# A recurrent layer's input projection: seven products of half matrices in place of eight, for the later blocks

### What is the reference?

```python
def cell(h, x):                       # D = 1024, 4 sequences, T = 1024 steps
    gi = x @ W_ih + b_ih              # W_ih: [1024, 3072]
    gh = h @ W_hh + b_hh              # W_hh: [1024, 3072]
    r = sigmoid(i_r + h_r); z = sigmoid(i_z + h_z)
    n = tanh(i_n + r * h_n)
    return (1 - z) * n + z * h
hs = scan(cell, cond, x)              # [4, 1024, 1024]
# then a router with 8 experts, the best 2 of each token, low rank 128:
out = x + sum_e combine[:, e] * (hs @ Wa[e] @ Wb[e])
```

### Which lines change?

For the projections of blocks 2 to 15 (made while blocks 1 to 14 run), the 8 x 24 tiles are grouped in another way. Output columns m and m + 12 make a pair (12 pairs). For a pair, W_ih is a 2 x 2 matrix of halves (two output columns by the lower and upper half of the 1024 inputs), and x a 2 x 2 matrix (input halves by steps 0 to 31 and 32 to 63). Their product is made by seven products of half matrices instead of eight (Strassen's, in Winograd's form), each 4 half tiles: 4 fp32 matmuls of 128 columns. So a block has 12 x 7 x 4 = 336 half tiles where it had 192 tiles of 256 columns. `quarter_schedule` lays them out: 3 in the end group and 2 or 3 in the mid group (2 in 31 steps, 3 in 29), (0, 3) in step 0, (1, 3) in step 1, none in steps 62 and 63.

The sums of W_ih's halves (4 of 128 x 512 a pair) are made once, on VectorE while block 0 runs (`add_w`), and stored to DRAM with the halves themselves (`store_w`, four transfers of 512 KB a pair). While they land, SP waits. Later blocks load halves of 256 KB with 2 KB rows, in three slots (`load_half`). The sums of x (4 of 128 x 512 a block) are made on VectorE in step 0 after part 1 (`add_x`). x is now turned in steps 62 and 63 of the block before, after part 1. The products p1, p2 and p5 are copied out of their bank by ScalarE, p6, p7, p3 and p4 are added by VectorE (p7 with two instructions). A product that ends in the mid group is taken ahead of part 0 (and ScalarE's gates) of that step, one that ends in the end group after part 1 of that step. The seven products use the two banks in turn; a product starts when the one before it in its bank has been taken.

To make room, `r_cand` and `cand_in` share `h_cand`'s buffer, `ranks` lies in `spread`, and the experts' output row `yrow` lies in the buffer of expert weights A, so that `load_a` also waits for the row to be written out.

```diff
+PRODUCTS = ["p1", "p6", "p2", "p5", "p7", "p3", "p4"]
+BANK = [0, 1, 0, 1, 0, 1, 0]
+ADDS = [False, False, True, False, False, True, True]
...
+            def store_w(pair):
+
+                sp.wait_ge(w_sum_ready, 4 * (pair + 1))
+                for s in range(2):
+                    sp.dma_start(wi_dram[(pair + s * NPAIR) * P:(pair + s * NPAIR + 1) * P, :],
+                                 w_i[s].rearrange("p c n -> p (c n)")).then_inc(w_sum_out, DMA)
+                sp.dma_start(ws_dram[pair * P:(pair + 1) * P, 0:2 * HT], wb_x[:, :]).then_inc(w_sum_out, DMA)
+                sp.dma_start(ws_dram[pair * P:(pair + 1) * P, 2 * HT:4 * HT], wa_x).then_inc(w_sum_out, DMA)
+                sp.wait_ge(w_sum_out, (pair + 1) * 4 * DMA)
...
+                if what == "p7":
+                    dve.wait_ge(gi_copied, 3 * pair + 3)
+                    nc.vector.tensor_tensor(stage[1][:, other], bank, stage[1][:, other], ALU.add).then_inc(gi_summed, 1)
+                    dve.wait_ge(gi_summed, 5 * pair + 2)
+                    nc.vector.scalar_tensor_tensor(stage[1][:, other], stage[1][:, other], add[1], partial[:, :],
+                                                   ALU.add, ALU.add).then_inc(gi_summed, 1)
...
+                    if n and not last:
+                        for q in ended_products(PLAN_Q[t][0]):
+                            add_products(n + 1, q)
                     for half in range(2):
                         part(n, t, half)
...
+                    if n + 2 < NB and t >= TB - 2:
+                        for c in range((t - TB + 2) * NC // 2, (t - TB + 3) * NC // 2):
+                            transpose_x(n + 2, c)
+                    if n and not last:
+                        if t == 0:
+                            add_x(n + 1)
+                        for q in ended_products(PLAN_Q[t][1]):
+                            add_products(n + 1, q)
...
+                    if c == 0:
+                        pe.wait_ge(w_half_in[q % WH], ((f - 2) * (NPAIR * NP // WH) + q // WH + 1) * DMA)
...
+                        if pair == 0 and s < 2:
+                            pe.wait_ge(gi_read, 2 * NM)
+                        elif s < 2:
+                            pe.wait_ge(gi_summed, 5 * (pair - 1) + 4 + s)
+                        elif what in ("p5", "p4"):
+                            pe.wait_ge(gi_summed, 5 * pair + (1 if what == "p5" else 2))
+                        else:
+                            pe.wait_ge(gi_copied, 3 * pair + {"p2": 1, "p7": 2, "p3": 3}[what])
+                    for j in range(NQ):
+                        ins = nc.tensor.matmul(
+                            ps_i[(pair + BANK[s]) % 2][j * Q:(j + 1) * Q, 0:COLS // 2],
+                            w_half[q % WH][:, c, j * Q:(j + 1) * Q],
+                            x_of[what][:, c, :, :].rearrange("p t b -> p (t b)"),
+                            start=(c == 0 and not ADDS[s]), stop=(c == per - 1),
```

More of the change, by code:

```diff
@@ L65, with quarter_schedule @@
 AT_REST = 20
+def quarter_schedule(steps, tiles):
+    rest = tiles - 7 - 5 * (steps - 4)
+    counts = [(0, 3), (1, 3)] + [(2 + (t * rest // (steps - 4) > (t - 1) * rest // (steps - 4)), 3)
+                                 for t in range(1, steps - 3)]
+    counts += [(0, 0)] * 2
+    assert sum(a + b for a, b in counts) == tiles
+    at, plan = 0, []
+    for a, b in counts:
+        plan.append((range(at, at + a), range(at + a, at + a + b)))
+        at += a + b
+    return plan
+PRODUCTS = ["p1", "p6", "p2", "p5", "p7", "p3", "p4"]
+BANK = [0, 1, 0, 1, 0, 1, 0]
+ADDS = [False, False, True, False, False, True, True]
+NP = len(PRODUCTS)
 def tile_schedule(steps, tiles):
@@ L194, in recurrence @@
         spread = sb("spread", [P, NEW, E])
+        ranks = spread[:, 0:E, :]
         new = sb("new", [P, NEW])
@@ L249, in recurrence @@
         w_i_in = [sem(f"w_ih_in{s}") for s in range(WR)]
+        w_half_in = [sem(f"w_half_in{s}") for s in range(WH)]
+        w_sum_ready = sem("w_sums_ready")
+        w_sum_out = sem("w_sums_out")
+        x_sum_ready = sem("x_sums_ready")
+        gi_copied = sem("gi_copied")
+        gi_summed = sem("gi_summed")
         gi_done = sem("gi_done")
@@ L318, in ended, with ended_products, column, done_before @@
             return [i // NC for i in tiles if i % NC == NC - 1]
+        def ended_products(tiles):
+            return [i // (NC // 2) for i in tiles if i % (NC // 2) == NC // 2 - 1]
+        def column(f, k):
+            return k if f == 0 else k // 2 + k % 2 * NPAIR
+        def done_before(f):
+            return min(f, 2) * NM + max(f - 2, 0) * (NPAIR * NP)
+        def pairs_before(f):
+            return (f - 2) * NPAIR
         def blocks_before(n):
@@ L476, in steps @@
                             load(k + i, i, s, *(set_of(k + i) if last else (0, k + i, k + i - 1)))
-                    if not last and t == X_LOAD:
+                    if n + 2 < NB and t == X_LOAD:
                         if experts:
@@ L1061, in take_y @@
                         act.wait_ge(y_free, before_k + (PER + 1))
-                nc.scalar.activation(yrows[tiles][:, hf * HALF:(hf + 1) * HALF], banks[tiles][:, 0:HALF], ACT.Copy,
+                to = yrow if k < LOOPED else last_yrows[tiles]
+                nc.scalar.activation(to[:, hf * HALF:(hf + 1) * HALF], banks[tiles][:, 0:HALF], ACT.Copy,
                                      scale=list_n[i % PER][:, 1:2]).then_inc(y_ready, 1)
@@ L1072, in steps @@
                 for t in range(TB):
+                    if n and not last:
+                        for q in ended_products(PLAN_Q[t][0]):
+                            copy_product(n + 1, q)
                     gates(n, t)
-                    if not last:
-                        for m in ended([*PLAN[t][0], *PLAN[t][1]]):
-                            act.wait_ge(gi_done, (n + 1) * NM + m + 1)
-                            act.wait_ge(gi_out[m % 2], ((n + 1) * (NM // 2) + m // 2) * DMA)
-                            evict(n + 1, m)
+                    if n == 0:
+                        for k_ in ended([*PLAN[t][0], *PLAN[t][1]]):
+                            act.wait_ge(gi_done, done_before(1) + k_ + 1)
+                            act.wait_ge(gi_out[k_ % 2], (NM // 2 + k_ // 2) * DMA)
+                            evict(1, k_)
+                    elif not last:
+                        for q in ended_products(PLAN_Q[t][1]):
+                            copy_product(n + 1, q)
                     if t in AT_RECORD:
@@ L1200, in steps, with project_next @@
                 for t in range(TB):
-                    tiles = ((), ()) if last else PLAN[t]
+                    tiles = ((), ()) if last else PLAN[t] if n == 0 else PLAN_Q[t]
+                    def project_next(some):
+                        if n == 0:
+                            project(some, 1, WL)
+                        else:
+                            project_products(some, n + 1)
                     pe.wait_ge(parts_ready[0], n * TB + (t + 1))
```

220 lines of the change are left out of this document (175 added, 45 removed).

### What did one profiled run look like?

One profiled execution on the slowest core, in us unless ns is written; L12 is line 12 of the kernel. 1 busy time (PEld: TensorE's weight loads), 2 busy tenths in 40 slices (PEclk: granted clock), 3 DMA queues, 4 the chain that ended last, 5 costly groups with the idle time before them and its releaser, 6 DMA issues.

```text
span 9778.2 us, 508936 instructions
## 1 busy us (share of the span) xinstructions
PE 9700.7 (99%) x230296; PEld 6400.4 (65%) x230296; DVE 5579.8 (57%) x29395; ACT 1203.6 (12%) x4787; POOL 488.2 (5%) x1142
## 2 busy tenths in 40 slices
PE   7999999999999999999999999999999999999999
PEld 4666666565566656766767667676676666667666
DVE  5555555555555555555555555555555555555664
ACT  2111111111111111111111111111111111111111
POOL 1000000000000000000000000000000000000100
PEclk9999999999999999999999999999999999999999
DMA  7122121212222122222222222222222222222343
GB/s 172 39 47 46 45 52 42 50 41 48 48 46 49 39 48 64 67 59 61 59 66 65 63 61 59 65 64 62 64 56 68 62 66 62 58 62 61 86 102 90
DMA packets 1421725, 602.11 MB, mean 62 GB/s; under 512 B 852816, under 2 KB 1373520, under 8 KB 1419536
## 3 DMA queue, kind: packets, MB, share of 16 engines
q1 hardware_dynamic: 1395216, 491.58, 21.7%
q0 software_dynamic: 24336, 77.98, 3.5%
HBM read 436.35 MB, written 159.72 MB: 61 GB/s over the span
## 4 chain that ended last, share of the span: by engine, by line
PE 98%; DVE 1%; DMA 1%; SPq 0%; issue 0%; ACT 0%; DVEq 0%
PE gh_ps L1114 81%; PE gi_ps L1136 13%; PE y_ps L1174 1%; PE y_ps L1187 1%; PE route_ps L1147 1%; DMA w_ih_tile<-in_L_cond_W_ih 1%; PE gh_ps L1258 0%; DVE gh L839 0%; PE gi_ps L1174 0%; PE gi_ps L1187 0%; SPq L358 0%; PE gi_ps L1244 0%; SPq L353 0%; DVE gh_sum L845 0%; ACT gate L1037 0%
## 5 line engine op out<-in xcount | busy, mean ns | idle before, releaser
L1114 PE MATMUL gh_ps<-w_hh_parts,h_parts 128*12 128x288 bf16 (+1 forms) x196608 | 8353.7, 326 | 20.1 <-issue 9.6
L1114 PEld LDWEIGHTS gh_ps<-w_hh_parts,h_parts 128*12 128x12 bf16 x196608 | 5325.2, 88 | 2728.7 <-issue 93.3
L839 DVE STREAM_TRANSPOSE gh<-gh_ps 128x288 f32<-128x288 f32 (+1 forms) x2048 | 1193.6, 583 | 2768.2 <-PE gh_ps L1114 2725.1
L1136 PE MATMUL gi_ps<-x_t,w_ih_tile 128*32 128x256 f32 x24576 | 1681.0, 382 | 44.5 <-DMA w_ih_tile<-in_L_cond_W_ih 44.3
L1037 ACT ACTIVATE gate<-pre 128x24 f32<-128x24 f32 (+1 forms) x2048 | 471.2, 230 | 7488.9 <-DVE pre L852 7488.9
L1136 PEld LDWEIGHTS gi_ps<-x_t,w_ih_tile 128*32 128x32 f32 x24576 | 808.8, 111 | 566.8 <-DMA w_ih_tile<-in_L_cond_W_ih 49.6
L845 DVE TENSOR_REDUCE gh_sum<-gh 128x36 f32<-128x108 f32 (+1 forms) x2048 | 652.0, 318 | 71.1
L860 DVE TENSOR_TENSOR r_cand<-h_cand,gate 128x12 f32<-128x12 f32 (+1 forms) x2048 | 360.2, 176 | 434.1 <-ACT gate L1037 434.0
L1040 ACT ACTIVATE cand<-cand_in 128x12 f32<-128x12 f32 (+1 forms) x2048 | 441.9, 216 | 930.4 <-DVE cand_in L863 930.4
L872 DVE TENSOR_TENSOR zn<-one_minus_z,cand 128x12 f32<-128x12 f32 (+1 forms) x2048 | 361.0, 176 | 243.2 <-ACT cand L1040 5.3
L885 DVE TENSOR_TENSOR h_parts<-shared,h_parts 128x12 bf16<-128x12 f32 (+1 forms) x2048 | 359.9, 176 | 219.2 <-DVE shared L880 8.3
(11 more groups left out here) (140 smaller groups left out, 1802.2 us busy)
## 6 DMA issues: line engine op xcount, KB each, us to landing
w_ih_tile<-in_L_cond_W_ih SPq DMA_DIRECT2D x1544, 128.0 KB, 2.8
gi_scratch<-gi_stage SPq DMA_DIRECT2D x384, 128.0 KB, 2.5
gi<-gi_scratch SPq DMA_DIRECT2D x256, 192.0 KB, 4.4
shared<-wa_by_partition SPq DMA_DIRECT2D x58, 512.0 KB, 4.2
expert_b<-in_L_ffn_Wb SPq DMA_DIRECT2D x58, 512.0 KB, 5.2
x_raw<-expert_rows_of_h SPq DMA_DIRECT2D x228, 128.0 KB, 2.8
x_raw<-in_x SPq DMA_DIRECT2D x272, 64.0 KB, 2.2
window_rows<-shared SPq DMA_DIRECT2D x124, 128.0 KB, 2.3
```

The source lines that it names most:

```text
L839: nc.vector.transpose(gh[k][:, :, :, :], ps[k][sp_][:, 0:GATES * n * Q].rearrange("p (q c i) -> p q c i", q=GATES, i=Q))\
L1114: ins = nc.tensor.matmul(ps[k_out][t % 2][j * Q:j * Q + SPLIT * B, 0:GATES * (o1 - o0) * Q], h_parts[:, (t - 1) % 2, c, :, :].rearrange("p ...
L1136: ins = nc.tensor.matmul(ps_i[m % 2][j * Q:(j + 1) * Q, 0:COLS], w_i[m % slots][:, c, j * Q:(j + 1) * Q], x_t[:, c, :, :].rearrange("p t b ...
```

### How fast was the old version?

| | us |
|---|---|
| median of 3 runs | 9774.73 (9772.03 to 9777.17) |
| the profiled execution | 9779.99 |
| its span, first to last instruction | 9778.2 |
| TensorE busy (matmuls) | 9700.7 |
| VectorE busy | 5579.8 |
| ScalarE busy | 1203.6 |

### What did the forecast say?

TensorE, busy 9700.7 of 9778.2 us, was taken as the bound. From the profiled 9779.99: -133 + 3 (transposes) + 4 (block 0) = -126, 9654; the runs' median lies 5.3 lower: 9648, range 9634 to 9700.

### Faster or slower?

Run time went down by 1.3%.

The changed kernel takes 9650.72 us, median of 4 runs (9647.02 to 9652.97); the kernel before, run beside it, 9773.38 (9771.52 to 9777.17). The ratio is 0.9874, interval 0.9857 to 0.9891: 122.7 us faster. 9648 was predicted. The predicted sum was -126 against the profiled execution.

A forecast was written before the change was run, and what follows sets the result against it.

The forecast's parts named there:

- 133 - 3 = 130: Blocks 2 to 15's projections: 133 us saved on TensorE, less 3 us for moving the transposes of x.
- TensorE, 9.5 us a block: Projection matmuls: 192 tiles (82.6 us) replaced by 336 half tiles of 0.2175 us (73.1 us), saving 9.5 us a block.
- Product boundaries, 0: TensorE's waits and end signals for 84 products a block in place of 24 columns: 60 more of each, costing 0.
- Takings, 0: VectorE's instructions taking products from their banks, about 290 ns each, fit its idle time ahead of part 0: cost 0.
- The leads of 0.65 and 0.81: How early VectorE finishes before TensorE needs it: part 0 by 0.65 us, part 1 by 0.81 with three mid-group half tiles.
- SP at step 56, 0: SP's queue: a W_ih half delayed behind x's issues, 11.1 + 3 us, lands just under the 14.4 available: cost 0.
- the forecast's bound of 28: Upper limit for late W_ih halves from SP's queue at step 56: 2 us a block, 28 in all.
- the prediction's own signs of being wrong: Half tiles over 0.24 us, L839 on part 0 no longer waiting for TensorE, or TensorE waiting for W_ih's halves.
- Block 0, +4: Block 0: SP waits for 2 MB of stores before loading the next even column; two pairs late, 4 us added.
- Transposes of x, +3: Transposes moved to steps 62 and 63: the first delay has no end group behind it, 0.2 us a block, 3 in all.
- The slower rival: VectorE's extra work delays the next step's part 0 beyond its 0.65 us lead: 9950 us at 1.0 us late; 4 in 100.

The follow-up runs named there:

- the kernel before with split tiles: The kernel before, each projection tile of blocks 1 and later cut into two matmuls of 128 columns: 9793.86 us, ratio 1.0018.
- the padding: The changed kernel with 1, 2 or 3 extra VectorE instructions behind each taking of a product: 9651.37, 9679.67 and 9807.74 us.
- x spread: The changed kernel with the 16 transfers of x issued four at a time in steps 55 to 58, not all in step 56: 9647.71 us.
- three paddings: The changed kernel with three extra VectorE instructions behind each taking of a product: 9807.74 us, ratio 1.0034 to the kernel before.
- the first experiment: The changed kernel with takings of products that end in the mid group moved behind part 1, ScalarE's copies behind its gates: 10146.02 us, ratio 1.038.

### Why was the prediction right?

**The sum.** By my own count from each block's step 0, block by block in the two traces, the 14 blocks gave 125.3 us where 133 - 3 = 130 were forecast, 8.95 each. The last block is 2.5 shorter, block 0 0.7 longer (+4 forecast), and the first step starts 5.8 earlier (not forecast; the first loads differ from run to run, and this one I don't credit to the change). -125.3 - 2.5 + 0.7 - 5.8 = -132.9, the 133.0 of the profiled executions. The forecast of 9648 is 2.7 us off the median, and that nearness is partly luck. Errors of opposite sign helped: 5 us too much gain for the 14 blocks; against it 3 too much for block 0's loss, 2.5 of the last block and 6 of an earlier start that nobody had in the sum; and the places of the two profiled executions beside their medians. The mechanism and its main term, 9.5 us a block, don't rest on it.

**TensorE, 9.5 us a block: right.** Half tiles of 0.217 to 0.22 in the change and in the kernel before with split tiles.

**Product boundaries, 0: right**, shown by 3528 more waits and, apart from them, 3528 more signals.

**Takings, 0: right, and the place is the reason.** They took 284 to 352 ns on VectorE (290 estimated); the three fused ones (L1096, L1101, L1104) took 346 to 352. The leads of 0.65 and 0.81 came out to the hundredth. That the gap was large, not just large enough, is shown by the padding: more than the takings' own work again was free.

**SP at step 56, 0: wrong in six of the 13 blocks in which x is loaded beside the halves.** "11.1 + 3 is just under the 14.4" held no margin: in block 3 the issue took 11.72 us and the landing 3.75, 15.5 in all. In blocks 5, 7, 10 and 12 the issues took 10.96 to 11.43 and the landings 3.58 to 4.11, so it was the landing, more than the issue, that was put too low. TensorE waited some 0.26 to 0.86 us in blocks 3, 5, 6, 7, 10 and 12 (by the starts of its matmuls; the view of waits lists four, 1.7 us). About 3 us of the forecast's bound of 28. A wait for the halves was among the prediction's own signs of being wrong, and for this term it was.

**Block 0, +4: it was +0.7.** The stores ahead of the columns' loads hardly held TensorE up. Which part of my chain of store times was too long no run took apart.

**Transposes of x, +3: next to nothing.** They are now in step 62, beside the earlier trace rows; VectorE in order of time, changed kernel:

```profile
1307.34 2.12 DVE L875 STREAM_TRANSPOSE projection<-x_raw 128x256 f32<-128x256 f32 x4
1309.54 0.48 DVE L941 STREAM_TRANSPOSE gh<-gh_ps 128x288 f32<-128x288 f32 x1
```

Part 0 follows 0.08 us behind them. The total wait for `h_parts` rose by 0.3 us over all blocks. In the chain, from the start of step 62 of blocks 2 and 4 to the next block's first end group it is 24.88 and 24.89 us, for 24.86 and 24.85 before; single blocks take up to 0.25 longer, before as after.

**What else is missing.** Holes of about 1.1 us stand in the middle of 72 recurrent matmuls; the chain in block 7, step 33:

```profile
4530.04 1.30 PE gh_ps L1321 x40
4531.35 1.08 issue
4532.43 1.80 PE gh_ps L1321 x32
```

Another of 1.16 is at 7320.94 (block 12, step 13), and similar ones at these two steps in the traces with more signals (0.94 and 1.16) and with x spread (1.00 and 1.09). The trace with more waits has five of 0.60 to 1.03 elsewhere. The kernel before has none of the kind in blocks 1 to 14, but the kernel before with split tiles has one of 1.17, at 7694.06. So they don't belong to the seven products alone. Nothing that the profile shows was waited for. The cause is open. Together with the waits for `w_ih_sums` this is some 5 of the 8 us between 133 and 125; the rest I can't place, beyond pieces under 0.35 us at the ends of blocks.

**The slower rival** asked for takings of 3.3 us together in the usual step. No run reached that: with three paddings, 3 x 0.68 = 2.0 us more a product, the gain is gone (1.0034), but a usual step's single taking is then 2.4 us, and the loss comes mostly from the few steps with two (my estimate above). So the gap and the lead of the rival are borne out, its threshold for the usual step is not tested. The dearest wrong price was that of a late taking, in the first experiment's expectation: by the prediction's own leads it was looked for in the next step, and it struck in the same one.

### What carries over to other kernels?

Where TensorE is the bound and fully fed, price a saving of matmuls by the duration of the very form that takes their place, and then spend the effort on the leads: for each engine beside it, how early is it now, and by how much does the change shorten that. Before a result's taking is moved later, follow its bank to the next product that needs it, down to the group in the same step: the wait there costs more than its length when the granted clock falls behind it. A margin of a few tenths of a microsecond in a queue ("just under") is to be booked as a small cost and not as 0, above all behind 16 issues in a row.

### What was not expected of the hardware?

- 3.37 us of idling in a TensorE that was otherwise full were followed by a granted clock of 0.63 (mean over 4.61 us): 1.69 us more for 72 matmuls, half of the wait's own price again. Waits of 2.2 to 2.5 us had the same behind them in 21 of 42 places.
- 3528 more groups of waits that are met already moved the median by 3.2 us, and as many signals by 0.8, neither to be told from the runs' scatter.
- Twice as many weight loads for each column streamed (128 in place of 256) cost 5 to 7 ns a tile, with everything else that cutting a matmul in two adds.
- One issue of x on SP's queue is mostly 0.43 us, and now and then 0.8 to 2.8: 16 of them took 9.5 to 11.7 us in blocks 1 to 13 of the changed kernel.
